# V's bias in a graph attention layer: added to the weighted sums by VectorE instead of into V by TensorE

## The diff under test

The matmul that put bv into V's PSUM is left out on the path taken here (`fast`). GpSimd keeps each row's in-mask sum in `zz[:, 0]` and writes its scaled form to a new `zin`. In chunks 1 to 4 VectorE adds bv times `zz[:, 0]` to O in place in PSUM, in a loop of four operations ahead of the four scalings. In the last stage it forms `zin` = sum times coef and adds bv times that to the residual row before it waits for O. bv is now loaded to all 128 partitions.

```diff
@@ load_biases (SP)
-                sp.wait_ge(bv_zero, 1)
-                sp.dma_start(bvrow[0:BK, 0:D], bv.rearrange("(a d) -> a d", a=1).partition_broadcast(BK))\
+                sp.dma_start(bvrow[:, 0:D], bv.rearrange("(a d) -> a d", a=1).partition_broadcast(P))\
@@ start (POOL)
-            pool.memset(bvrow[:, :], 0.0).then_inc(bv_zero, 1)
+            pool.memset(bvrow[:, D:DV], 0.0).then_inc(bv_zero, 1)
@@ shares (POOL)
-                pool.tensor_tensor(zz[:, 0, cols], zz[:, 0, cols], ee[:, 0, cols], ALU.mult)
+                pool.tensor_tensor(zin[:, cols], zz[:, 0, cols], ee[:, 0, cols], ALU.mult)
...
-                pool.tensor_tensor(coef[:, cols], zz[:, 0, cols], zz[:, 1, cols], ALU.add).then_inc(zdone, 1)
+                pool.tensor_tensor(coef[:, cols], zin[:, cols], zz[:, 1, cols], ALU.add).then_inc(zdone, 1)
@@ chunks (DVE)
                             dve.wait_ge(ring_full, n + 1)
+                            o = ps[4 + n % 4][:, D * (b % 2):D * (b % 2) + D]
+                            dve.scalar_tensor_tensor(out=o, in0=bvrow[:, 0:D], scalar=zz[:, 0, t:t + 1], in1=o,
+                                                     op0=ALU.mult, op1=ALU.add).then_inc(biased, 1)
+                        for b in range(CT):
+                            t = CT * (c - 1) + b
+                            n = ring[("O", c - 1, b // 2)]
+                            dve.wait_ge(biased, t + 1)
                             xo = x1[(c - 1) % 3][:, b, :]
@@ finish (DVE)
                 dve.wait_ge(x1t_loaded[p % 2], 16 * (p // 2 + 1))
+                dve.tensor_scalar(zin[:, col(t)], zz[:, 0, col(t)], coef[:, col(t)], None, ALU.mult)\
+                   .then_inc(share_done, 1)
+                dve.wait_ge(share_done, p + 1)
+                dve.scalar_tensor_tensor(out=x1t[p % 2][:, :], in0=bvrow[:, 0:D], scalar=zin[:, col(t)],
+                                         in1=x1t[p % 2][:, :], op0=ALU.mult, op1=ALU.add).then_inc(biased, 1)
+                dve.wait_ge(biased, HT + p + 1)
                 dve.wait_ge(o_full, p + 1)
@@ chunks, values (PE)
-                        pe.matmul(o, pick[:, :], bvr[:, :], start=True, stop=False)
+                        if not fast:
+                            pe.matmul(o, pick[:, :], bvr[:, :], start=True, stop=False)
                         for kk in range(KD):
                             last = mm3(pe, o, KTh[:, kk, w], KTl[:, kk, w], Vwh[:, kk, :], Vwl[:, kk, :],
-                                       False, kk == KD - 1)
+                                       fast and kk == 0, kk == KD - 1)
```

More of the change, by code:

```diff
@@ L125, in gnn_kernel @@
         zz = sb("zz", [P, 2, TILES], F32)
+        zin = sb("zin", [P, TILES], F32)
         nmx = sb("nmx", [P, TILES], F32)
@@ L318, in gnn_kernel @@
         coef_done = sem("coef_done")
+        biased = sem("biased")
+        share_done = sem("share_done")
         spilled = sem("spilled")
@@ L878, in split_weights @@
                 act.wait_ge(bias_loaded, 16 * 4)
+                act.wait_ge(bv_zero, 1)
                 act.activation(bvr[:, :], bvrow[:, :], ACT.Copy).then_inc(w_hi, 1)
```

## The program it belongs to

```python
h = jnp.maximum(_layernorm(x, axis=-1), 0.0)
x = x + gcn(h, adj, W, b)                      # adjacency product, then W
h = jnp.maximum(_layernorm(x, axis=-1), 0.0)
query, key, value = h @ Wq.T + bq, h @ Wk.T + bk, h @ Wv.T + bv
a = jnp.where(mask, query @ key.T * scale, 0.0)
scores = (a + adj + adj) * jnp.where(mask, 1.0, -1000000.0)
softmax = jax.nn.softmax(scores, axis=-1) * mask
x = x + softmax @ value
```

## Where the time went without the edit

| | |
|---|---|
| time, median of 3 | 715.15 us (715.1 to 715.61) |
| profiled execution: time, span | 717.67 us, 715.8 us |
| granted TensorE clock, mean | 0.987 |
| busy over the span: PE, DVE, ACT, POOL | 673.4, 585.6, 437.3, 271.1 us |
| 503 to 520 us: PE busy | 14.89 of 17.00 us |
| 395 to 503 us: PE matmuls after POOL's Alo / after DVE's KTl | 2.2 us / 1.4 us idle |
| bias matmuls of V (L1681) | 32, median 281 ns, 405.2 to 502.8 us |

### Its profile

One profiled execution on the slowest core, in us unless ns is written; L12 is line 12 of the kernel. 1 busy time (PEld: TensorE's weight loads), 2 busy tenths in 40 slices (PEclk: granted clock), 3 DMA queues, 4 the chain that ended last, 5 costly groups with the idle time before them and its releaser, 6 DMA issues.

```text
span 715.8 us, 10076 instructions
## 1 busy us (share of the span) xinstructions
PE 673.4 (94%) x3733; PEld 578.6 (81%) x3733; DVE 585.6 (82%) x965; ACT 437.3 (61%) x492; POOL 271.1 (38%) x382
## 2 busy tenths in 40 slices
PE   1898799999999999999999999999899999999996
PEld 0676588788888888888888999897888888889886
DVE  4899997999999999899997588867666676676673
ACT  4658796867796877968621465654545445554452
POOL 4427563566556446475251555650000000000000
PEclk9999899999999999999999999999999999999999
DMA  8999999899999999999731022423655565555510
GB/s 316 426 422 415 396 398 379 358 406 349 409 424 415 381 420 381 406 425 380 244 126 45 31 84 89 158 98 104 235 179 170 181 206 173 165 193 191 168 54 18
DMA packets 43150, 186.48 MB, mean 261 GB/s; under 512 B 3895, under 2 KB 23512, under 8 KB 27608
## 3 DMA queue, kind: packets, MB, share of 16 engines
q1 hardware_dynamic: 43096, 185.78, 68.0%
HBM read 179.47 MB, written 6.29 MB: 260 GB/s over the span
## 4 chain that ended last, share of the span: by engine, by line
PE 77%; DVE 10%; ACT 3%; issue 3%; DMA 3%; POOL 3%; SPq 0%; POOLq 0%; DVEq 0%; ACTq 0%
PE ps L421 25%; PE ps L423 24%; PE ps L422 24%; PE ps L1772 4%; DVE alo L1068 2%; DMA row<-in_adj_dram 2%; ACT row L824 1%; DVE aggT L1155 1%; DVE mn L1124 1%; DVE mnb L1129 1%; DVE Wlo L1171 1%; DMA offr<-in_adj_dram 1%; DVE aggT L1153 1%; POOL Alo L733 1%; PE ps L1643 1%
## 5 line engine op out<-in xcount | busy, mean ns | idle before, releaser
L421 PE MATMUL ps<-ahi,Ghi 128*128 128x512 f32 x512 | 204.0, 399 | 26.1 <-POOL Glo L688 12.4
L422 PE MATMUL ps<-alo,Ghi 128*128 128x512 f32 x512 | 202.9, 396 | 0.0
L423 PE MATMUL ps<-ahi,Glo 128*128 128x512 f32 x512 | 202.4, 395 | 0.0
L1068 DVE TENSOR_TENSOR alo<-raw,ahi 128x2048 fp32r<-128x2048 f32 (+1 forms) x65 | 162.6, 2530 | 5.5 <-ACT ahi L839 3.5
L421 PEld LDWEIGHTS ps<-ahi,Ghi 128*128 128x128 f32 x512 | 98.4, 192 | 49.6 <-issue 15.8
L824 ACT ACTIVATE row<-row 128x4096 f32<-128x4096 f32 (+1 forms) x32 | 112.3, 3511 | 7.5 <-DMA row<-in_adj_dram 7.5
L423 PEld LDWEIGHTS ps<-ahi,Glo 128*128 128x128 f32 x512 | 98.3, 192 | 20.8
L422 PEld LDWEIGHTS ps<-alo,Ghi 128*128 128x128 f32 x512 | 98.4, 192 | 20.4
L696 POOL CAST ahi<-raw 128x2048 fp32r<-128x2048 f32 x32 | 70.0, 2187 | 53.9 <-PE ps L423 47.7
L839 ACT ACTIVATE ahi<-raw 128x2048 fp32r<-128x2048 f32 (+1 forms) x33 | 61.2, 1858 | 33.2 <-PE ps L423 28.6
L831 ACT ACTIVATE row<-row,nboff 128x4096 f32<-128x4096 f32 (+1 forms) x17 | 61.6, 3621 | 28.1 <-DVE nboff L1131 25.1
(11 more groups left out here) (165 smaller groups left out, 1297.4 us busy)
## 6 DMA issues: line engine op xcount, KB each, us to landing
row<-in_adj_dram SPq DMA_DIRECT2D x30, 2048.0 KB, 11.2
raw<-in_adjT_dram SPq DMA_DIRECT2D x56, 1024.0 KB, 8.8
adjr<-in_adj_dram SPq DMA_DIRECT2D x16, 1024.0 KB, 5.3
offr<-in_adj_dram SPq DMA_DIRECT2D x15, 1024.0 KB, 5.0
raw<-in_adjT_dram SPq DMA_DIRECT2D x16, 512.0 KB, 7.1
xg<-in_x_dram SPq DMA_DIRECT2D x16, 256.0 KB, 8.0
row<-in_adj_dram SPq DMA_DIRECT2D x4, 1024.0 KB, 11.6
xa<-in_x_dram SPq DMA_DIRECT2D x4, 512.0 KB, 4.3
```

Source lines behind the costliest of these rows:

```text
L421: e.matmul(o, lh, rh, start=first, stop=False)
L422: e.matmul(o, lh, rl, start=False, stop=False)
L423: return e.matmul(o, ll, rh, start=False, stop=last)
L1068: dve.tensor_tensor(alo[w % RAWS][:, part], raw[w % RAWS][:, part], ahi[w % RING_A][:, part].bitcast(F32), ALU.subtract).then_inc(lo_dve, 1)
```

## On the chip

The edit hardly moved the run time (+0.31%).

The changed kernel took 718.71 us (median of 22 runs, 714.11 to 721.75), the kernel before 716.22 us in its 22 runs (714.44 to 719.53). The ratio is 1.0031, with a 95% interval of 1.0018 to 1.0044: slower by 1.3 to 3.2 us. The 715.15 us given ahead of the prediction was the median of the first three of those runs of the kernel before.

What follows compares the result with a forecast made beforehand. TensorE was taken to bound the chunks and the last stage. From 715.15 us, +2.4 for chunks 1 to 3 and -1.2 for chunk 0 and chunks 4 to 7 gave 716.35; predicted 716.4 us, range 713.8 to 717.9.

Steps and rivals of the forecast that it cites:

- That the additions would cost more than the matmuls give: Chunks 1 to 3: additions ahead of the scalings lose some 0.8 us per chunk, where 0.48 was to be won.
- The additions of chunk 4, forecast as hidden: In chunk 4 other matmuls stand between, so VectorE's additions there are hidden.
- The size per chunk: 0.8 us in each of chunks 1 to 3, 2.4 in all: Tile 3's values end at about 424.2 us instead of 423.42 in each of these chunks, together +2.4 us.
- Chunk 0 gains 0.48 us: Chunk 0 keeps the full per-chunk gain of its removed bias matmuls, 0.48 us.
- In chunks 4 to 7 about half of the matmuls' 1.9 us survives: About half of 4 x 0.48 us survives, since TensorE idles there anyway, waiting for VectorE or the softmax.
- The price of 0.12 us for each removed matmul: 28 matmuls in 3.37 us give 0.12 us each; removing 32 gains at most 3.85 us, 0.48 a chunk.
- TensorE is busy for 13.00 of 13.00 us: In one stretch of the chunks TensorE was always busy, VectorE for 10.21 us; TensorE was taken to bound both stages.
- Nothing is added in the last stage: VectorE's 1.30 us idle before each row's final operation takes in the share (about 0.2) and addition (about 0.45).

## Review

### Why the prediction was right in direction and wrong in size

The main cause of the measured loss is where VectorE's additions stand. In the kernel the values of tiles 2 and 3 are written to the two PSUM banks that hold O, and TensorE waits until VectorE has read them out. Four additions ahead of the four scalings keep both banks 1.6 us longer. TensorE waited for them 3.8 us in total in chunks 1 to 3, where it had not waited at all. With the additions left out that wait was gone and chunk 3's score operation came 3.4 us earlier than in the changed kernel. With four operations of the same length behind the values, writing elsewhere, it was 3.4 us earlier as well, and the kernel took 715.60 us against 718.71. With the additions and scalings ordered bank by bank, which frees the first bank sooner and the second as late, it stayed at 718.91 us.

**That the additions would cost more than the matmuls give.** Right, and for the reason given: it was argued from when the banks came free and when TensorE reached them, and that is what the trace shows. Forecast were 1.2 us more than the kernel before, measured 2.2 (1.3 to 3.2). The additions of chunk 4, forecast as hidden, were: TensorE waited for none of them.

**The size per chunk: 0.8 us in each of chunks 1 to 3, 2.4 in all.** Undersized, and the first of the two steps that failed. Counted from an event early in chunk 0, chunk 3's score operation started 2.88 us later than before, and chunk 4's first values 3.11 us. From the first value matmul to the first score matmul chunk 1 took 4.29 us against 3.37, 0.92 more; chunks 2 and 3 took 4.56 and 4.55 against 3.36, 1.2 more. In chunks 2 and 3 the estimate was taken over from chunk 1, although VectorE starts its scalings 0.41 us behind the first value matmul in chunk 2 (434.59 and 435.00) and only 0.14 behind it in chunk 1 (420.05 and 420.19). The banks are late by that much more, 0.27 us.

**Chunk 0 gains 0.48 us.** The second step that failed: it gained nothing. The score operation did start 0.44 us earlier, but the operation behind it was held by GpSimd and ended when it had always ended. Before the change (GpSimd's b0 addition, VectorE's operation of 4 columns):

```profile
410.73 2.40 POOL L728 TENSOR_TENSOR xa<-xa,b0row 128x1024 f32<-128x1024 f32 x1
412.35 0.81 DVE L1422 TENSOR_SCALAR nmx<-mx 128x4 f32<-128x4 f32 x1
```

and after it:

```profile
410.20 2.40 POOL L730 TENSOR_TENSOR xa<-xa,b0row 128x1024 f32<-128x1024 f32 x1
411.39 1.23 DVE L1432 TENSOR_SCALAR nmx<-mx 128x4 f32<-128x4 f32 x1
```

VectorE's operation ends at 413.16 and 412.62 us, 0.03 and 0.02 us behind GpSimd's end. In chunks 1 to 3 of both kernels it takes 0.17 us. In all eight profiles it ends 0.02 to 0.03 us behind GpSimd's addition: with the bias matmuls it lasts 0.81 or 0.82 us, without them, where it starts earlier, 1.23 to 1.26. The Trainium skill, SBUF — State Buffer, "SBUF: two separate sides", says that a VectorE operation in a two-port mode and a GpSimd operation need the same pair of ports, which the one that starts first holds for its whole instruction while the other is blocked. The trace agrees, as far as the ends tell; no view shows the mode of this operation, and no run moved GpSimd's addition away from this place.

**In chunks 4 to 7 about half of the matmuls' 1.9 us survives.** A little too high, a third did: between chunk 4's first values and the last stage's second row the delay shrank from 3.11 to 2.46 us, 0.65 us for 16 matmuls. The rest went into waits for VectorE's KTl (2.1 us in three waits, 1.4 in one before) and for GpSimd's addition of b0 in chunk 5, for which VectorE idled 2.33 us after the change and 2.34 before.

**The price of 0.12 us for each removed matmul.** Right as the distance of two matmuls, wrong as a bound on the gain to be hoped for: without the matmuls and without any addition the kernel took 716.79 us against 716.16, a ratio of 1.0001 (0.9987 to 1.0016). By the end of the chunks it was 1.27 us ahead, not 3.85. In chunks 1 to 3 other things end just when TensorE's work does. In chunk 1 the score operation started 0.12 us behind GpSimd's mask addition. With that moved ahead of a 2.4 us operation chunk 1 gave 0.30 us, and chunks 2 and 3 nothing more, since TensorE then stood before banks that were not yet free. In chunk 2 of the kernel before, the slack was 0.45 us for tile 3 (bank free at 436.66 us, reached at 437.11) and 0.28 us for the scores (437.67 and 437.95), against 0.36 and 0.48 us by which three and four removed matmuls bring TensorE forward. The bank of the scores is late because ScalarE copies tile 0's values only behind a 2.1 us operation of its own (it writes `hn`, normalized rows), and VectorE waits 0.46 us for that copy. "TensorE is busy for 13.00 of 13.00 us" was read as "TensorE alone is the limit", and it is not.

**Nothing is added in the last stage.** Right as far as it can be told. VectorE's idle time ahead of a row's last operation went from 1.30 to 0.42 us and never to zero. From the first to the last row's result the changed kernel took 0.36 us longer than the kernel before. But a kernel with the same last stage, whose additions in chunks 1 to 3 stand behind the values, took as long as the kernel before, and the kernel before with only GpSimd's mask addition moved, which has none of VectorE's additions, took 0.24 us longer. So 0.3 us is the spread between executions.

**What the forecast left out.** In the first row of the last stage 0.63 us came back (the delay fell from 2.46 to 1.83 us), 0.49 of it because VectorE's wait for the first load of the other half's weights was shorter, 1.46 against 1.95 us.

**The time itself.** 718.71 us lies above the range of 713.8 to 717.9. About 1.1 us of that is the kernel before, 716.22 us over 22 runs and 715.15 in the first three, and 1.2 us the missed terms: chunk 0, put at a gain of 0.48 us and worth 0, and chunks 1 to 3, put at a loss of 2.4 us and costing 3.1. The other misses, 0.3 us too much hoped for in chunks 4 to 7, the 0.63 us that came back and the spread of the last rows, nearly cancel; that part is luck, as is that the sum took 1.2 us for gains that add up to 1.44 (0.48 and half of 1.92). The likeliest outcome named was a time within 0.2% of the kernel before (0.46, against 0.39 for slower); it came out 0.31% slower. With a spread of 5 us between runs of one kernel, a centre taken from three of them can be off by about as much as the forecast change (here 1.1 of 1.2 us).

### What to carry to other kernels

Before work is put on an engine "that has room", ask what it holds while the work is done. An operation in front of the one that frees a PSUM bank delays whoever needs the bank by its length less the slack there was (1.6 us of additions cost 0.9 to 1.2 us a chunk), and an operation of the same length some microseconds later, where the engine waits anyway, cost nothing. When a busy engine is relieved, list for each of its next waits how much earlier the awaited thing is ready: here the slacks were 0.45 us (tile 3's bank), 0.28 us (the scores' bank) and 0.1 us (GpSimd's mask), and they, not the 3.85 us of removed matmuls, bounded what chunks 1 to 3 could win.

### What the runs showed beyond that

In four of the eight profiles the TensorE clock fell in the first row of the last stage. Here it is in the changed kernel without its additions (windows of 2 us: PE busy, PEld, DVE, ACT, POOL, granted clock, DMA share, GB/s):

```profile
512.06:514.06 2.00, 2.00 (x10) 1.90 (x9) 0.69 (x1) 0.57 (x2) 0.00 (x0) 0.50 0.70 164
514.06:516.06 2.00, 2.00 (x8) 1.57 (x8) 0.85 (x2) 0.12 (x1) 0.00 (x0) 0.65 0.87 360
```

Ahead of it TensorE had been idle for 2.03 us, waiting for VectorE, which had waited for the load. A granted clock of 0.50 is the lower of its two levels, 1.2 GHz. From the first minimum of the other half's weights to the first row's result it took 11.66 to 11.76 us with this fall (additions left out, the same with the mask addition moved, additions behind the values, additions and scalings bank by bank) and 10.06 to 10.20 us without it (the kernel before, the same with the mask addition moved, the changed kernel, the changed kernel with its matmuls put back): 1.6 us. TensorE's idle time was 1.76 to 2.10 us in those with the fall and 1.67 to 2.25 in those without, so its length does not separate them; and behind an idle time of 2.2 us in chunk 4 the clock stayed at 1.00. It is why the kernel without additions ends its trace 0.18 us behind the kernel before although it left the chunks 1.27 us ahead, and probably part of why times of one kernel spread over 5 us. Whether a kernel is more or less prone to it was not settled, but the mean granted clocks of the runs differ: without the additions seven of 12 had 0.984 and took 716.48 to 717.66 us, and three had 0.990 and took 713.96 to 714.77, while of the 29 runs of the kernel before beside them only one was under 0.986 and 14 were at 0.989 or 0.990 (median 714.8 us). So some of what the removed matmuls give in the chunks may be lost again by the clock. The Trainium skill, TensorE: Matmul & The Clock Gate, "What's actually happening", says that the throttled clock is the default and that activity releases it; these windows agree in so far as the fall comes behind the longest idle time that TensorE has in the last stage.
